# Rest frequencies of the inverse transform as one 128-row chunk that holds high and low part

## What was changed

The rest chunk of `y` holds, in one 128-row chunk, high parts in rows 0 to 63 (32 values, written twice) and low parts in rows 64 to 127. `di` gets a tenth chunk: one for each row parity, in which the rows of the other parity are zero. The inverse takes the whole chunk against the high and the low `di`, two matmuls instead of three. Tile 2 of B is computed for its 32 used columns only, and written in two copies by each engine instead of four. The third piece of `di` grows from three chunks to four.

```diff
+DCH = KCH + 1
+    PIECES = (slice(0, 3), slice(3, 6), slice(6, DCH))
-        di = sb("f_di", [P, 2, KCH, QUAD], F32R)
+        di = sb("f_di", [P, 2, DCH, QUAD], F32R)
-        late = sb("f_late", [P, KCH * QUAD])
+        late = sb("f_late", [P, DCH * QUAD])
...
+                width = P if B_TILE[n] is not None else 2 * REST
...
-                        mm = pe.matmul(ps_b[:, i % 2, 0:2 * BS], hh[0:rows, a, s, B_COL[n]:B_COL[n] + P],
+                        mm = pe.matmul(ps_b[0:width, i % 2, 0:2 * BS], hh[0:rows, a, s, B_COL[n]:B_COL[n] + width],
...
-                    tiles = [(c, slice(0, P)), (c + 2, slice(0, P))]
+                    parts = [(a, c + d, e, c + d) for d in (0, 2) for a, e in ((0, 0), (0, 1), (1, 0))]
                     if kp == 0:
-                        tiles.append((KCH - 1, slice(64 * par, 64 * par + 64)))
-                    q = 0
-                    for c, rows in tiles:
-                        for a, e in ((0, 0), (0, 1), (1, 0)):
-                            mm = pe.matmul(ps_i[:, par, kp * QUAD:(kp + 1) * QUAD], y[rows, a, c, t * P:(t + 1) * P], di[rows, e, c, :],
-                                           start=(q == 0), stop=(q == 3 * len(tiles) - 1))
-                            q += 1
+                        parts += [(0, KCH - 1, e, KCH - 1 + par) for e in range(2)]
+                    for q, (a, cy, e, cd) in enumerate(parts):
+                        mm = pe.matmul(ps_i[:, par, kp * QUAD:(kp + 1) * QUAD], y[:, a, cy, t * P:(t + 1) * P], di[:, e, cd, :],
+                                       start=(q == 0), stop=(q == len(parts) - 1))
...
-                    for q in range(4):
-                        op = act.activation(y[32 * q:32 * (q + 1), 0, KCH - 1, cs], src[0:2 * REST, q % 2, :], ACT.Copy)
+                    for q in range(2):
+                        op = act.activation(y[32 * q:32 * (q + 1), 0, KCH - 1, cs], src[0:2 * REST, q, :], ACT.Copy)
...
-                    for q in range(4):
-                        rows = slice(32 * q, 32 * (q + 1))
-                        op = dve.tensor_tensor(y[rows, 1, KCH - 1, cs], src[0:2 * REST, q % 2, :], f(y[rows, 0, KCH - 1, cs]), ALU.subtract)
+                    for q in range(2):
+                        high, low = slice(32 * q, 32 * (q + 1)), slice(64 + 32 * q, 64 + 32 * (q + 1))
+                        op = dve.tensor_tensor(y[low, 0, KCH - 1, cs], src[0:2 * REST, q, :], f(y[high, 0, KCH - 1, cs]), ALU.subtract)
...
-                at = (64 + REST) * par
-                di[at:at + REST, KCH - 1], di[at + 32:at + 32 + REST, KCH - 1] = ire[rest], iim[rest]
+                for at in (REST * par, 64 + REST * par):
+                    di[at:at + REST, KCH - 1 + par], di[at + 32:at + 32 + REST, KCH - 1 + par] = ire[rest], iim[rest]
```

More of the change, by code:

```diff
@@ L1115, in filter_stage @@
         y = sb("f_y", [P, 2, KCH, QC], F32R)
-        late = sb("f_late", [P, KCH * QUAD])
-        raw = late[:, :].rearrange("p (c n) -> p c n", c=KCH)
+        late = sb("f_late", [P, DCH * QUAD])
+        raw = late[:, :].rearrange("p (c n) -> p c n", c=DCH)
         so = late[:, 0:2 * QUAD].rearrange("p (r n) -> p r n", r=2)
@@ L1357, in split_inverse @@
             def split_inverse(n):
-                cs = slice(3 * n, 3 * n + 3)
+                cs = PIECES[n]
                 act.wait_ge(c_loaded, 16)
@@ L1489, in _ @@
                 if k == 0:
-                    for n in range(3):
-                        cs = slice(3 * n, 3 * n + 3)
+                    for n, cs in enumerate(PIECES):
                         pool.wait_ge(c_hi, n + 1)
@@ L1585, in constants @@
     df = np.zeros([P, 2, QTILES, 2 * FQ], np.float32)
-    di = np.zeros([P, KCH, QUAD], np.float32)
+    di = np.zeros([P, DCH, QUAD], np.float32)
     for par in range(2):
```

## The computation

```python
# layer 0: x = x + attention(group_norm(x))          x: (8, 768, 32, 32)
# layer 1: x = x + filter(group_norm(x)), with 8 blocks of 96 channels:
xv = x.reshape(B, nb, bs, H, W)
xf = jnp.fft.rfft2(xv, axes=(-2, -1), norm='ortho')
xf = jnp.transpose(xf, (0, 1, 3, 4, 2))
xr, xi = _complex_add(*_complex_mul(real(xf), imag(xf), w1), b1)
mask = (jnp.sqrt(xr * xr + xi * xi + 1e-08) > 0.01)
xr, xi = _complex_add(*_complex_mul(xr * mask, xi * mask, w2), b2)
xf = jnp.transpose(jax.lax.complex(xr, xi), (0, 1, 4, 2, 3))
out = jnp.fft.irfft2(xf, s=(H, W), axes=(-2, -1), norm='ortho').reshape(B, C, H, W)
```

## The kernel as it stood

| what | value |
|---|---|
| median of 3 runs | 633.58 us (630.99 to 653.43) |
| the profiled execution's own time | 633.15 us |
| span of its slowest core (core 3) | 631.4 us (the cores: 624.8 to 631.4) |
| PE busy | 607.8 us, 96% |
| PEld (weight load) busy | 503.4 us, 80% |
| DVE busy | 445.8 us, 71% |
| ACT busy | 386.2 us, 61% |
| POOL busy | 124.8 us, 20% |
| PE's share of the chain that ended last | 79% |

### One profiled run, no edit

One profiled execution on the slowest core, in us unless ns is written; L12 is line 12 of the kernel. 1 busy time (PEld: TensorE's weight loads), 2 busy tenths in 40 slices (PEclk: granted clock), 3 DMA queues, 4 the chain that ended last, 5 costly groups with the idle time before them and its releaser, 6 DMA issues.

```text
span 631.4 us, 8838 instructions; the slowest of 8 cores (624.8 to 631.4 us)
## 1 busy us (share of the span) xinstructions
PE 607.8 (96%) x3179; PEld 503.4 (80%) x3179; DVE 445.8 (71%) x646; ACT 386.2 (61%) x634; POOL 124.8 (20%) x141
## 2 busy tenths in 40 slices
PE   6999999999999999999999999999999988899996
PEld 5889999888877777777777777777877788899985
DVE  4764334553478888888878888875778878686775
ACT  2454232323368988898898898899701246755761
POOL 3100000000030220221121010020546048323015
PEclk9999999999999999999999999999998998799999
DMA  8276978753357684485377367000170070032002
GB/s 243 63 205 228 261 185 240 215 192 126 131 151 206 161 191 98 100 191 122 90 180 149 80 140 149 22 11 24 41 235 13 8 215 14 19 102 86 1 2 100
DMA packets 62018, 78.74 MB, mean 125 GB/s; under 512 B 10100, under 2 KB 44788, under 8 KB 61848
## 3 DMA queue, kind: packets, MB, share of 16 engines
q1 hardware_dynamic: 60104, 72.76, 43.3%
q0 software_dynamic: 1872, 5.43, 2.8%
HBM read 51.83 MB, written 26.29 MB: 124 GB/s over the span
## 4 chain that ended last, share of the span: by engine, by line
PE 79%; ACT 7%; DVE 6%; issue 4%; DMA 2%; POOLq 0%; POOL 0%; SPq 0%; ACTq 0%; DVEq 0%
PE a_ps L586 16%; PE a_ps L589 8%; PE a_ps_m L191 6%; PE a_ps L237 6%; PE a_ps L238 5%; PE p_ps L1058 5%; PE a_ps L721 5%; PE a_ps L719 5%; PE a_ps L720 5%; PE f_ps_b L1260 4%; PE f_ps_i L1279 4%; PE f_ps_f L1224 3%; PE f_ps_a L1242 3%; ACT x L248 2%; DMA o_raw<-in_x 1%
## 5 line engine op out<-in xcount | busy, mean ns | idle before, releaser
L225 DVE TENSOR_REDUCE a_mx<-a_ps_m 128x1 fp32r<-128x1024 f32 x96 | 117.1, 1220 | 31.0 <-PE a_ps_m L191 31.0
L265 DVE TENSOR_TENSOR a_pl<-x,xt 128x1024 fp32r<-128x1024 f32 x96 | 117.9, 1228 | 17.1 <-ACT xt L256 16.9
L248 ACT ACTIVATE x<-a_ps 128x1024 f32<-128x1024 f32 x96 | 98.0, 1021 | 26.0 <-PE a_ps L238 24.1
L256 ACT ACTIVATE xt<-x 128x1024 fp32r<-128x1024 f32 x96 | 101.7, 1059 | 2.8
L586 PE MATMUL a_ps<-vd,xt 128*128 128x512 f32 x288 | 88.1, 394 | 0.0
L237 PE MATMUL a_ps<-a_q,a_k 128*128 128x512 f32 x192 | 76.2, 397 | 0.0
L719 PE MATMUL a_ps<-xt,vd 128*128 128x512 f32 x192 | 75.5, 393 | 0.5 <-ACT x L283 0.5
L721 PE MATMUL a_ps<-a_pl,vd 128*128 128x512 f32 x192 | 75.6, 394 | 0.0
L720 PE MATMUL a_ps<-xt,vd 128*64 128x512 f32 x192 | 75.5, 393 | 0.0
L238 PE MATMUL a_ps<-a_q,a_k 128*128 128x512 f32 x192 | 75.3, 392 | 0.0
L586 PEld LDWEIGHTS a_ps<-vd,xt 128*128 128x128 f32 x288 | 54.5, 191 | 11.9 <-issue 0.3
(11 more groups left out here) (170 smaller groups left out, 1062.8 us busy)
## 6 DMA issues: line engine op xcount, KB each, us to landing
qk_scr<-x SPq DMA_DIRECT2D x24, 512.0 KB, 3.0
a_q<-qk_scr SPq DMA_DIRECT2D x36, 256.0 KB, 6.3
a_k<-qk_scr SPq DMA_DIRECT2D x36, 256.0 KB, 6.8
wp<-in_L_conv_w_qkv SPq DMA_DIRECT2D x8, 768.0 KB, 7.0
v_scr<-x SPq DMA_DIRECT2D x24, 256.0 KB, 3.5
vd<-v_scr SPq DMA_DIRECT2D x12, 512.0 KB, 8.8
w_scr<-xt POOLq DMA_DIRECT2D x8, 509.2 KB, 4.4
rb<-rec_scr SPq DMA_DIRECT2D x12, 256.0 KB, 4.1
```

The source lines that it names most:

```text
L225: dve.reduce_max(att.mx[:, r, c:c + 1], att.ps_m[:, :], axis=AX.X).then_inc(att.max_read, 1)
L248: act.activation(att.prob[:, s % RP, :], att.ps_s[:, s % RS, :], ACT.Exp, scale=1 / math.sqrt(D)).then_inc(att.exp_done, 1)
L256: act.activation(att.ph[:, s % RP, :], att.prob[:, s % RP, :], ACT.Copy).then_inc(att.hi_done, 1)
L265: dve.tensor_tensor(att.pl[:, w, :], att.prob[:, w, :], f(att.ph[:, w, :]), ALU.subtract).then_inc(att.lo_done, 1)
```

## Expected

TensorE was taken to bound the kernel where the change acts. Matmul 1.75, copies 1.0 and columns 0.5, less 0.75 for the larger third piece, gave 2.5 us, from 633.6 to 631.1 us, range 628 to 634.5.

## Measured

The kernel now needs 1.4% less time.

| | before | after |
|---|---|---|
| median | 633.28 us (6 runs) | 624.3 us (6 runs, 623.67 to 626.95) |
| ratio | | 0.9862, 95% interval 0.9837 to 0.9887 |
| span of the slowest core | 631.4 us | 621.9 us |
| PE busy, matmuls | 607.8 us, x3179 | 597.8 us, x3167 |
| DVE busy, ACT busy | 445.8, 386.2 us | 445.3, 382.9 us |

The kernel is 1.4% faster, about 9 us. The forecast was 631.1 us with a range from 628.

The account below looks back on a forecast made before the run.

Parts of the forecast that it names:

- within 2%: Whole kernel: the time changes by no more than 2% either way; chance 0.96.
- A 64-row matmul was taken to cost what a 128-row one does: Each of the 12 inverses: one matmul less at 0.146 us gives 1.75 us, nearly all on the path.
- The copies: Filter stage: about 4 us less on each of ScalarE and VectorE, of which about 1 us counts.
- The 1 us of the opening: Opening of the filter stage, 529 to 531 us: the chain runs through both pairs of copies once, about 1 us.
- The nothing: Behind busy matmuls: the copies saved on ScalarE and VectorE are worth nothing.
- The premise that the chain that ended last meets ScalarE and VectorE only in the opening: From the first inverse on, the chain was taken as matmul after matmul almost to the end.
- 32 weight columns instead of 128: 48 matmuls of B: a fifth of 0.11 us each may come back, 1 us, half of it counted.
- The larger third piece of the transform matrix: Before the first inverse: 0.8 us more on GpSimd nearly uses the 1.4 us slack; a wait takes back 0.75 us.

## Review

### Why the prediction was wrong

The forecast was a gain of 2.5 us, to 631.1 us. Measured was a gain of 9.0 us, 633.28 to 624.3 us, ratio 0.9862 (0.9837 to 0.9887), outside the range of 628 to 634.5. That the change would stay within 2% held.

**The main cause of the gain is that TensorE no longer changes between 128-row and 64-row weights.** The rest matmuls of each inverse had 64 rows, among others of 128. With nothing changed but the height of these three, 64 to 128 rows (and the zero rows of the matrix that this needs), TensorE's own work between the first and the last inverse, which is the time less its waits, fell by 4.65 us with the number of matmuls unchanged. There were 24 such changes, so one costs 0.19 us. Two more kernels give the same price: the 64-row matmuls set one by one between 128-row ones (48 changes more) took 9.3 us more in that stretch, and the changed kernel put back to 64 rows, with less to multiply, took 4.6 us more work. The row that shows it is the weight load: in a run of equal heights it starts 0.12 us after the one before and overlaps it, at a change of height 0.32 us after.

The Trainium skill's page "TensorEngine Tiling (Array Packing)", section "Key Properties", says that a change of tiling mode drains TensorE. This trace agrees where the weights go from 128 to 64 rows or back (0.19 to 0.20 us each). Not every change of shape costs: loads 32 columns wide followed 128-column ones, and the reverse, without a gap, and so did 128-row loads and those of 96 or 97 rows (0.11 to 0.12 us). If those count as changes of mode too, the trace does not agree there. The changed kernel's weight loads on its slowest core (start us, us):

```profile
606.93 0.50 PEld L1263 LDWEIGHTS f_ps_b<-f_w,f_hh 97*32 97x32 f32 x6 [0.31 <-DVE f_y L1425]
607.41 1.72 PEld L1280 LDWEIGHTS f_ps_i<-f_di,f_y 128*128 128x128 f32 x14
609.06 0.53 PEld L1263 LDWEIGHTS f_ps_b<-f_w,f_hh 97*128 97x128 f32 x4
```

Six narrow loads of 97 and 96 rows and the step to the wide 128-row one take 0.48 us together, 0.08 us each; fourteen 128-row loads and the step to the 97-row one take 1.65 us, 0.118 each.

Step by step:

- A 64-row matmul was taken to cost what a 128-row one does, so that one matmul less in each of 12 inverses gives 12 x 0.146 = 1.75 us. This step failed. The matmul itself does cost the same, but the pace of 0.146 us was a mean over 15 matmuls with two changes of height in it. The true pace is 0.119 us. The term measures 12 x 0.119 = 1.4 us for the matmul and 4.65 us for the changes, 6.1 us together: an inverse takes 1.66 to 1.68 us, not 2.18.
- The copies were put at nothing behind busy matmuls, and at 1 us in the opening of the filter stage, ahead of the first inverse. The 1 us of the opening holds: two kernels that differ there by the copies alone took 43.17 and 42.06 us for it on cores without lowered clock, 1.1 us, and about 0.6 us apart on cores with some. The nothing was wrong. With four copies written again in the changed kernel the filter stage took 3.2 us more, 2.6 of them among the inverses. The saving had been judged against the kernel before, where TensorE waited 1.9 us in all between the inverses. Once an inverse was 0.5 us shorter, four copies made TensorE wait 4.7 us. The same halving of the copies in the kernel before shortened that stretch by only 0.9 us. So most of what fewer copies give among the inverses is that the faster TensorE does not wait. The premise that the chain that ended last meets ScalarE and VectorE only in the opening was not quite so either: in the kernel before it passed once more, among the inverses, through their writes of another tile of B (start us, us, what):

```profile
613.48 0.34 ACT f_y L1346
...
613.85 0.37 DVE f_y L1425
```

- 32 weight columns instead of 128 were to give a fifth of the pace in 48 matmuls, half of that counted: 0.5 us. In the trace such loads start every 0.09 us instead of 0.11, 48 x 0.022 = 1.1 us. Right in kind, low by half; no kernel changed the columns alone.
- The larger third piece of the transform matrix was to take back 0.75 us, as a wait of the first inverse. On the slowest core it took nothing that can be seen: the inverse came 0.17 us after GpSimd's end, right behind the matmuls before it. But on the three of eight cores whose granted clock was 1.00 there, TensorE stood idle for 1.46 us until 0.07 us after GpSimd's end, where it had been 0.70 us on the two such cores before: 0.76 us. So this wait was forecast rightly, and the lowered clock of the other cores hid it. In a second profile of the changed kernel six of eight cores waited so, three of them with lowered clock and for 0.2 to 0.3 us.

The sum by the trace of one core with like clock in both kernels: TensorE's work from the first to the last inverse 68.95 to 62.28 us, which is 6.7 us (4.65 changes of height, 1.4 the matmul, about 0.7 the narrow loads that fall in it), its waits unchanged at 1.9 us, and 0.9 us in the opening: 7.6 us. The rest of the measured 9.0 us lies in the filter stage as well: from its start to the last inverse the median of the eight profiled cores fell from 117.9 to 108.7 us, by 9.2 us. The lowered clock in the opening fits that difference, 6.8 to 13.7 us at 1.2 GHz before and 3.4 to 10.2 us after. The slowest core before had 3.4 us more of it than the core of the sum, and its stage was 1.0 us longer. Whether the change or chance made these periods shorter was not isolated.

### What to carry to other kernels

Look at the starts of single weight loads around a matmul of another height before pricing it by the mean pace of the matmuls around it; here two changes of height cost more than three matmuls, and padding a contraction to 128 rows with zeros in the constant operand was the cheaper form. When one engine is made faster, price the work of the others against its new pace: copies that had cost 0.9 us among the inverses would have cost 2.6. And look at all cores: the wait for the larger piece was on three of eight, and not on the slowest one.

### What the runs showed of the hardware

- A change between 128-row and 64-row weights cost 0.19 to 0.20 us, in either direction, with no instruction of its own in the trace; it stands as idle time before the weight loads (1.6 + 1.6 us for 24 changes, 4.6 + 4.8 us for 72). A change between 128 and 32 weight columns cost nothing, nor did one between 128 rows and 96 or 97. The moving data changed its rows with the weights in all of these, so which of the two it hangs on stays open.
- In the opening of the filter stage, where TensorE was busy for 40.2 of 46.6 us, the granted clock fell to half (1.2 GHz) on nearly every core, for 3.4 to 13.7 us in all on most. On some it fell shortly before the first inverse and stayed at half for 20.5 us, with TensorE busy throughout (20.50 us). In the kernel before with two copies a core that spent 20.5 us at 1.2 GHz took 77.7 us from the first to the last inverse, against 69.9 to 70.0 us on the others.
- GpSimd's subtraction over 128x768 as third piece took 1.82 to 2.36 us from core to core, and over 128x1024 it took 2.36 to 2.90 us, while the two 128x768 pieces ahead of it took 1.8 to 1.9 us on every core. On one core VectorE's 96x544 instruction beside the larger piece took 2.82 us, and 0.93 us in the mean over the filter stage before. What they shared was not looked into.
